# An attention block's key stage, turned to token-major: joint projection and an fp32 weighted sum

## The chip, the cores and the metric
The kernel runs on 8 cores of one Trainium2 chip, one image of a batch of 8 on each core, the same program everywhere and no exchange between cores. The metric is the time of one execution in microseconds, that of the slowest core.

## The reference
For one image x of 256 channels and N = 128 x 128 = 16384 positions ("tokens") two layers are computed. Layer 0 is linear attention on a group-normalised x, layer 1 a 1x1 convolution whose weights adapt to the image; only layer 0 is touched here.

```python
xn = group_norm(x, 32 groups)                      # no affine part
q, k, v = split(qkv_w @ xn)                        # 4 heads of 32, 16384 tokens
q = softmax(q, over the 32 of a head) * 32**-0.5
k = softmax(k, over all tokens)
context = k @ v.T / N                              # 32 x 32 a head
y = conv_w @ (context.T @ q) + conv_b
x = x + gamma * instance_norm(y) + beta
x = x + adaptive_conv1x1(group_norm(x))            # layer 1
```

## The kernel before
x stays in SBUF as `x_sb` [128, 32 chunks, 2 halves of the channels, 512 tokens]. The program is written by engine: each engine has its own list of instructions, in an order written out by hand, and the lists meet in semaphores (`wait_ge`, `then_inc`). There are four stages.

Statistics (0 to 62 us): x is loaded, VectorE and ScalarE take sums for the group norm, whose scale RR is folded into the projection weights `wqk`; a small product gives the mean's share of q as a bias (`qbias`, L782).

The key stage (62 to 264 us) goes over 32 chunks of 512 tokens, g = 0 to 31. Matrix products keep precision by splitting a factor into a high part in fp32r and a low part (the rest): `xhl` holds both parts of x, `wqk` both of the weights, and `PARTS` lists the three products (high high, high low, low high). For each chunk:
- ScalarE writes the high part of x (`high`, L484), VectorE the low part (`low`, L953; GpSimd for chunks 0 and 1, L372).
- TensorE projects keys and queries (`product_k`, `product_q`, L709), weights stationary, 512 tokens moving, so that channels lie on partitions. 
- VectorE takes the keys' maximum of the chunk (`maximum_k`, L1020) and the running one (L1024), ScalarE the exponential with it as bias (L516). The four 128x128 tiles go back through TensorE to put tokens on partitions (`transpose_k`, L727), and are split into high and low (L530 ScalarE, L1058 VectorE).
- The host also passes x by tokens (`x_tok`); SP loads a chunk into `xt`, ScalarE (L536) and GpSimd (L391, `low_tokens`) split it. `product_S` (L759 to L761) sums x over tokens with the exponentials as weights, in 12 matmuls of 256 or 258 columns (two columns of ones give the sum of the weights), and VectorE adds that to `acc`, scaled by `alpha`, the change of the running maximum (`accumulate`, L1053).
- The queries are copied with their bias (L542), transposed (`transpose_q`, L727), and go through the softmax over 32: maximum L1032, shift L1037, exponential L546, sum L1043, reciprocal L1047, scaling on GpSimd (`scale_q`, L398), split (L552 and L403). TensorE adds their Gram matrix (`gram_matrix`, L768) and transposes them back (`transpose_back`, L747); ScalarE copies that (L558) and SP spills it to HBM (`spill`, L274).

The last chunk's weighted sum is one of true fp32 operands (L817), without a split. A short passage then forms the context, the output product MT and the variance of y from the Gram matrix (L823 to L871). The mixing stage (264 to 314 us, `mixed`, L854) multiplies the spilled queries, and the layer 1 stage (to 427 us, L933) does the second convolution.

TensorE's list in the key stage, for one g: transpose_k(g-1), product_k(g), transpose_back(g-2), product_q(g), product_S(g-1), gram_matrix(g-2), transpose_q(g). VectorE's: low_e(g-1) L1058, maximum_k(g), sums_q(g-1), low(g+1), accumulate(g-1), shift_q(g). SP loads tokens two chunks ahead, when `low_tokens` has freed the buffer.

Of the kernel before, what the change touches and what calls it, by code (L numbers as in the profile page):

```python
# [25 lines left out]
def block_program(nc, x, x_tok, qkv_t, conv_t, vecs_in, w1_t, se1_t, se_w, out):  # L26
# [38 lines left out]
    with ctx:  # L65
# [3 lines left out]
        def sem(name):  # L69
# [24 lines left out]
        e_k = work[:, 0:2 * T].rearrange("p (u n) -> p u n", u=2)  # L94
        e_tok = e_k[:, NCH % 2, :].rearrange("p (t c) -> p t c", t=NT)
# [9 lines left out]
        xt = sb("xt", [P, 2, NT * C])  # L105
        xt_v = xt[:, :, :].rearrange("p u (t c) -> p u t c", t=NT)
# [52 lines left out]
        raw_slots = [xt[:, 0, :].rearrange("p (c n) -> p c n", c=2), raw_slots[0],  # L159
                     xt[:, 1, :].rearrange("p (c n) -> p c n", c=2)] + raw_slots[1:]  # L160
# [7 lines left out]
                xt[:, :, :].rearrange("p u c -> p (u c)").rearrange("p (j o) -> p j o", j=J // 2)]  # L168
# [19 lines left out]
        def final(n, o, cols):  # L188
# [4 lines left out]
        ps_qbias, ps_vbias = PS[:, 4, 0:1], PS[:, 5, 0:P]  # L193
# [16 lines left out]
        xh_ready, xl_ready = sem("xh_ready"), sem("xl_ready")  # L210
        k_ps, negmax_ready, ek_ready, alpha_ready = (sem(n) for n in ("k_ps", "negmax_ready", "ek_ready", "alpha_ready"))
        eT_ps, eh_ready, el_ready, S_ps, acc_done = (sem(n) for n in ("eT_ps", "eh_ready", "el_ready", "S_ps", "acc_done"))
        xth_ready, xtl_ready = sem("xth_ready"), sem("xtl_ready")
        qc_ps, qc_sb, qt_ps, q_shift = (sem(n) for n in ("qc_ps", "qc_sb", "qt_ps", "q_shift"))
# [28 lines left out]
        def mix_high_ready(engine, n):  # L243

            engine.wait_ge(q_in[raw_slot[n]], 16 * raw_use[n])
            if n >= 3:
                engine.wait_ge(ring_full, NH * (n - 2))
            elif n == 0:
                engine.wait_ge(qc_ps, NCH)
            elif n == 1:  # L250
                engine.wait_ge(S_ps, NCH - 1)
            else:
                engine.wait_ge(gram_ps, NCH - 1)

        @block.sync
        def _(sp):
# [9 lines left out]
            def load_tokens(g):  # L266
                u = g % 2
                if g >= 2:
                    sp.wait_ge(xtl_ready, g - 1)
                sp.dma_start(xt_v[:, u, :, :], x_tok[g]).then_inc(xt_in[u], 16)  # L270
# [11 lines left out]
            def load_se(h, k):  # L282
                js = slice(k * (J // SE_PIECES), (k + 1) * (J // SE_PIECES))
                dst = se_0 if h == 0 else xt[:, :, :].rearrange("p u c -> p (u c)").rearrange("p (j o) -> p j o", j=J // 2)
                off = 0 if h == 0 else J // 2
                sp.dma_start(dst[:, js.start - off:js.stop - off, :], se_w[h][:, js, :]).then_inc(se_in[h], 16)
# [19 lines left out]
            sp.wait_ge(qc_ps, NCH - 1)  # L306
            load_queries(0)
            spill(NCH - 3)
            sp.wait_ge(xtl_ready, NCH - 1)
            load_queries(1)  # L310
            sp.wait_ge(qt_ps, NCH)
            load_queries(2)
# [32 lines left out]
        def _(pool):  # L345
# [24 lines left out]
            for g in range(2):  # L370
                pool.wait_ge(xh_ready, g + 1)
                gp.tensor_tensor(xhl[:, g, 1, :, :], x_sb[:, g, :, :], xhl[:, g, 0, :, :].bitcast(F32),  # L372
                                 ALU.subtract).then_inc(xl_ready, 1)
# [15 lines left out]
            def low_tokens(g):  # L389
                pool.wait_ge(xth_ready, g + 1)  # L390
                gp.tensor_tensor(xt_hl[:, :, S1C:S1C + C], xt_v[:, g % 2, :, :], xt_hl[:, :, 0:C].bitcast(F32),  # L391
                                 ALU.subtract).then_inc(xtl_ready, 1)

# [17 lines left out]
            scale_q(NCH - 2)  # L411
            low_q(NCH - 2)
# [58 lines left out]
        def _(act):  # L471
# [6 lines left out]
            sc.activation(xt_hl[:, :, C:S1C], ones[:, 0:NT * (S1C - C)].rearrange("p (t c) -> p t c", t=NT), ACT.Copy)  # L478


            def high(g):
                if g >= 2:
                    act.wait_ge(qc_ps, g - 1)
                sc.activation(xhl[:, g % 2, 0, :, :], x_sb[:, g, :, :], ACT.Copy).then_inc(xh_ready, 1)  # L484

            act.wait_ge(x_in[0], 16)
            for g in range(2):
                high(g)
            act.wait_ge(shift_ready, 1)
            for n, c in enumerate(SIDE):  # L490
                for k in range(2):
                    if c + k < NCH - 8:
                        act.wait_ge(x_in[(c + k) // 2], 16)
                    else:
# [4 lines left out]
                              bias=side_shift[:, 0:1], accum_out=side_sq[:, n:n + 1]).then_inc(side_sums, 1)  # L499
            act.wait_ge(xgvar_ps, 1)  # L500
# [4 lines left out]
            for w in (1, 0):  # L505
                cols = slice(w * HID, (w + 1) * HID)
                for h in range(NH):
                    sc.activation(wqk[:, 0, h, cols], wT[:, h, cols], ACT.Copy, scale=RR[:, h:h + 1]).then_inc(wh_ready, 1)  # L508


            def exp_k(g):
                u = g % 2
                act.wait_ge(negmax_ready, g + 1)
                if g >= 2:
                    act.wait_ge(eT_ps, g - 1)
                sc.activation(e_k[:, u, :], ps_k[u], ACT.Exp, bias=shifts[:, (g + 1) % 3, 0:1],  # L516
                              accum_out=k_sum[:, :] if g == NCH - 1 else None).then_inc(ek_ready, 1)
# [7 lines left out]

            def copy_eT(g):
                act.wait_ge(eT_ps, g + 1)
                if g >= 1:
                    act.wait_ge(S_ps, g)
                sc.activation(e_hl[:, :, 0, :], ps_eT.rearrange("p (t c) -> p t c", t=NT), ACT.Copy).then_inc(eh_ready, 1)  # L530

            def high_tokens(g):
                act.wait_ge(xt_in[g % 2], 16 * (g // 2 + 1))
                if g >= 1:
                    act.wait_ge(S_ps, g)
# [691 lines left out]
```

## Time and profile before

| what | value |
|---|---|
| time, median of 2 runs | 428.79 us (427.96 to 429.63) |
| profiled execution, its own time | 428.66 us |
| its span on the slowest core (6) | 426.9 us |
| spans of the 8 cores | 422.5 to 426.9 us |
| statistics / key stage with passage / mixing / layer 1 | 62 / 202 / 50 / 113 us |

The span runs from the first to the last instruction on the core; the execution's time has some 2 us around it. The stages are told apart by the lines that run on TensorE (L709, L854, L888 on). A stage's time is set by the engine whose list has no gaps there.

### The profile page before, as it was taken

Reading aid. Unit: us, or ns where it says so; the run is one execution under the profiler, and the core shown is the slowest. Engines: PE = TensorE matmul, PEld = TensorE weight load, DVE = VectorE, ACT = ScalarE, POOL = GpSimd, SP = SyncE. Lnnn points to the kernel's source line nnn. Section 1 sums busy time; section 2 is a strip of 40 time slices with the busy share of each in tenths; the row PEclk is TensorE's granted clock in tenths of the full one; section 3 lists DMA queues with packets and bytes.
Section 4 is the critical chain, followed back from the end, with each engine's and each line's share of the span. In section 5 each row is a group of like instructions: output and inputs, shape, how many; then the busy total and the mean of one; then the engine's idle time right before and its main releaser. Section 6 shows DMA issues by size and latency. Waiting matters only on the chain.

```text
span 426.9 us, 6110 instructions; the slowest of 8 cores (422.5 to 426.9 us)
## 1 busy us (share of the span) xinstructions
PE 366.3 (86%) x2046; PEld 317.0 (74%) x2046; DVE 318.2 (75%) x528; ACT 275.4 (64%) x491; POOL 266.1 (62%) x184
## 2 busy tenths in 40 slices
PE   0000099999999999999999999999999999999996
PEld 0000087889998899889998887888887888888885
DVE  3677676988888888888888874888854676676764
ACT  0300627899999999999999985798963443344430
POOL 2400002998888988899888975999944443443431
PEclk9999999999999999999999999988889888888888
DMA  7999956334433444334443458685931434434434
GB/s 207 316 346 341 335 190 161 107 117 148 149 124 116 132 147 144 111 118 149 148 124 120 129 148 242 220 293 155 201 73 51 190 154 164 182 147 182 164 155 190
DMA packets 24928, 73.57 MB, mean 172 GB/s; under 512 B 2624, under 2 KB 3008, under 8 KB 24640
## 3 DMA queue, kind: packets, MB, share of 16 engines
q1 hardware_dynamic: 24896, 73.17, 52.5%
q8 instruction: 17, 0.28, 0.3%
q14 instruction: 15, 0.12, 0.1%
HBM read 47.99 MB, written 26.21 MB: 174 GB/s over the span
## 4 chain that ended last, share of the span: by engine, by line
PE 83%; SPq 7%; DMA 5%; DVE 2%; ACT 1%; issue 1%; DVEq 0%; POOL 0%; ACTq 0%
PE PS L933 23%; PE PS L709 20%; PE PS L854 12%; SPq L259 7%; PE PS L727 6%; DMA x_sb<-x 5%; PE PS L759 3%; PE PS L768 3%; PE PS L760 3%; PE PS L761 3%; PE PS L747 3%; PE PS L684 2%; PE PS L911 1%; PE PS L817 0%; ACT work L542 0%
## 5 line engine op out<-in xcount | busy, mean ns | idle before, releaser
L709 PE MATMUL PS<-xhl,wqk 128*128 128x512 f32 x384 | 104.7, 408 | 0.3 <-ACT wqk L508 0.3
L933 PE MATMUL PS<-xhl,e_hl 128*128 128x512 f32 (+1 forms) x378 | 96.8, 425 | 0.0
L933 PEld LDWEIGHTS PS<-xhl,e_hl 128*128 128x128 f32 x378 | 80.5, 215 | 16.1
L462 POOL TENSOR_TENSOR xhl<-x_sb,xhl 128x512 fp32r<-128x512 f32 x32 | 41.5, 1299 | 62.6 <-ACT xhl L662 56.8
L391 POOL TENSOR_TENSOR xt_hl<-xt,xt_hl 128x1024 fp32r<-128x1024 f32 x31 | 68.4, 2205 | 14.8 <-ACT xt_hl L536 14.8
L709 PEld LDWEIGHTS PS<-xhl,wqk 128*128 128x128 f32 x384 | 67.5, 189 | 12.0 <-issue 0.5
L662 ACT ACTIVATE xhl<-x_sb 128x512 fp32r<-128x512 f32 x62 | 39.0, 632 | 56.6 <-PE PS L933 56.6
L398 POOL TENSOR_TENSOR work<-work,bn 128x512 f32<-128x512 f32 x32 | 58.4, 1827 | 21.4 <-DVE bn L1047 21.4
L1184 DVE SCALAR_TENSOR_TENSOR x_sb<-PS,sm,x_sb 128x512 f32<-128x512 f32 (+1 forms) x65 | 48.0, 742 | 30.8 <-PE PS L933 29.7
L687 PE MATMUL PS<-sm,group 128*128 128x2 f32 x2 | 0.6, 349 | 54.0 <-DVE sm L979 54.0
L970 DVE BATCH_NORM_STATS2 bn<-x_sb 128x6 f32<-128x512 f32 x56 | 34.9, 682 | 15.5 <-DMA x_sb<-x 15.5
L1134 DVE SCALAR_TENSOR_TENSOR x_sb<-PS,sm,x_sb 128x1024 f32<-128x1024 f32 x30 | 38.5, 1284 | 7.7 <-PE PS L854 7.2
L536 ACT ACTIVATE xt_hl<-xt 128x1024 fp32r<-128x1024 f32 x31 | 32.9, 1063 | 13.5 <-PE PS L761 13.4
L403 POOL TENSOR_TENSOR qhl<-work,qhl 128x512 fp32r<-128x512 f32 x31 | 40.1, 1294 | 0.9 <-ACT qhl L552 0.9
L687 PEld LDWEIGHTS PS<-sm,group 128*128 128x128 f32 x2 | 0.5, 313 | 53.9 <-issue 53.9
L953 DVE TENSOR_TENSOR xhl<-x_sb,xhl 128x1024 fp32r<-128x1024 f32 x30 | 35.4, 1180 | 3.0 <-ACT xhl L484 3.0
L629 ACT ACTIVATE wide<-x_sb,sm 128x1024 bf16<-128x1024 f32 x31 | 35.2, 1137 | 1.4 <-DVE x_sb L1134 1.0
L759 PE MATMUL PS<-xt_hl,e_hl 128*128 128x258 f32 x124 | 35.3, 285 | 0.2 <-issue 0.2
L760 PE MATMUL PS<-xt_hl,e_hl 128*128 128x256 f32 x124 | 35.0, 282 | 0.0
L761 PE MATMUL PS<-xt_hl,e_hl 128*128 128x258 f32 x124 | 34.8, 280 | 0.0
L727 PE MATMUL PS<-ident,work 128*128 128x128 f32 x256 | 33.3, 272 | 0.6 <-DVE work L1037 0.6
L484 ACT ACTIVATE xhl<-x_sb 128x1024 fp32r<-128x1024 f32 x32 | 33.2, 1041 | 0.0
(217 smaller groups left out, 728.4 us busy)
## 6 DMA issues: line engine op xcount, KB each, us to landing
xt<-x_tok SPq DMA_DIRECT2D x32, 512.0 KB, 3.9
x<-x_sb SPq DMA_DIRECT2D x31, 512.0 KB, 2.6
x_sb<-x SPq DMA_DIRECT2D x12, 1024.0 KB, 21.8
q_dram<-work SPq DMA_DIRECT2D x32, 256.0 KB, 2.3
work<-q_dram SPq DMA_DIRECT2D x9, 512.0 KB, 6.3
x_sb<-x SPq DMA_DIRECT2D x7, 512.0 KB, 20.6
xt<-q_dram SPq DMA_DIRECT2D x6, 512.0 KB, 5.4
work<-se_w SPq DMA_DIRECT2D x4, 512.0 KB, 6.5
```

Of the source, the lines that this page charges most:

```text
L391: gp.tensor_tensor(xt_hl[:, :, S1C:S1C + C], xt_v[:, g % 2, :, :], xt_hl[:, :, 0:C].bitcast(F32), ALU.subtract).then_inc(xtl_ready, 1)
L398: gp.tensor_tensor(q4, q4, qinv[:, u, :].rearrange("p (t e) -> p t e", e=HEADS)[:, :, :, None] .to_broadcast([P, NT, HEADS, DH]), ALU.mult ...
L403: gp.tensor_tensor(qhl_tok[:, g % 2, :, 1, :], q_tok[:, g % 2, :, :], qhl_tok[:, g % 2, :, 0, :].bitcast(F32), ALU.subtract).then_inc(ql_r ...
L462: gp.tensor_tensor(xhl[:, b, 1, h, :], x_sb[:, n, h, :], xhl[:, b, 0, h, :].bitcast(F32), ALU.subtract).then_inc(x1l_pool, 1)
L709: last = mm(dst, wqk[:, a, h, w * HID:(w + 1) * HID], xhl[:, g % 2, b, h, :], start=(n == 0), stop=(n == len(PARTS) * NH - 1))
L727: last = transpose(dst[:, t * P:(t + 1) * P], src[:, t * P:(t + 1) * P], ident[:, :])
L759: mm(ps_S, e_hl[:, t, 0, :], high, start=(t == 0), stop=False)
L760: mm(ps_S[:, 0:C], e_hl[:, t, 0, :], low, start=False, stop=False)
L761: last = mm(ps_S, e_hl[:, t, 1, :], high, start=False, stop=(t == NT - 1))
L854: last = mm(mix_ring[n % 2 * NH + h][:, c, :], MThl[:, a, h * P:(h + 1) * P], q_pairs[n][:, c, b, :], start=(m == 0), stop=(m == len(PARTS ...
L933: last = mm(final(n, o, cols), WS[:, a, h, o * P:(o + 1) * P], parts[:, b, h, cols], start=(h == 0 and m == 0), stop=(h == NH - 1 and m == ...
L1184: v_.scalar_tensor_tensor(x_sb[:, n, o, cols], final(n, o, cols), DD[:, o:o + 1], x_sb[:, n, o, cols], ALU.add, ALU.add).then_inc(ring_use ...
```

## The change
Keys and queries of a chunk are projected together, with x stationary (four tiles of 128 tokens) and the 256 columns of weights moving, so the result has tokens on partitions and needs no forward transposes. The maximum of keys is then over partitions: VectorE takes it over the four tiles (`maximum_k`, out [128, 128]), TensorE transposes it (`transpose_max`), VectorE reduces the row and forms the running maximum (`running_max`), TensorE spreads it to a row on all partitions (`row_of_max`), ScalarE copies it (`copy_row`), VectorE adds it to the keys (`shift_k`), ScalarE takes the exponential. The weighted sum uses fp32 operands as they are, in 4 matmuls of 258 columns a chunk; the splits of the tokens and of the exponentials go. The high part of x is written centred (bias NM = minus the group mean), in two halves, and both low halves are formed on VectorE with one instruction each; `qbias` goes. Tokens are loaded into rows with two ones behind each 256 values. The last chunk takes the same path as the others.

```diff
+        ps_qk = [PS[:, 2 * u:2 * u + 2, :].rearrange("p b (t c) -> p (b t) c", c=2 * HID) for u in range(2)]
+        ps_q, ps_k = ([ps[:, :, w * HID:(w + 1) * HID] for ps in ps_qk] for w in range(2))
+        ps_qT, ps_kmax, ps_krow = PS[:, 4, :], PS[:, 7, 2 * P:3 * P], PS[:, 7, 3 * P:4 * P]
...
             for g in range(NCH - 2):
+                load_tokens(g + 2)
                 if g >= 1:
                     spill(g - 1)
-                load_tokens(g + 2)
...
-            low_tokens(0)
-            for g in range(NCH - 2):
+            for g in range(NCH - 1):
                 scale_q(g)
-                low_tokens(g + 1)
                 low_q(g)
...
+            def high(g, h):
+                if g >= 2:
+                    act.wait_ge(qk_ps, g - 1)
+                sc.activation(xhl[:, g % 2, 0, h, :], x_sb[:, g, h, :], ACT.Identity, bias=NM[:, h:h + 1]).then_inc(xh_ready, 1)
...
+            def exp_k(g):
+                u = g % 2
+                act.wait_ge(k_shift, g + 1)
+                sc.activation(e_tok[:, u, :, :], e_tok[:, u, :, :], ACT.Exp).then_inc(ek_ready, 1)
...
+            def copy_row(g):
+                act.wait_ge(krow_ps, g + 1)
+                sc.activation(k_row, ps_krow, ACT.Copy).then_inc(krow_ready, 1)
...
             for g in range(NCH - 1):
+                if g + 2 < NCH:
+                    high(g + 2, 0)
+                    high(g + 2, 1)
                 if g >= 1:
+                    high_q(g - 1)
...
+                copy_row(g)
+                exp_q(g)
+                exp_k(g)
+                rescale(g)
+                if g >= 2:
+                    copy_qT(g - 2)
...
+            def project(g):
+                if g >= 1:
+                    pe.wait_ge(xl_dve, NH * (g + 1))
                 if g >= 2:
+                    pe.wait_ge(q_shift, g - 1)
+                    pe.wait_ge(k_shift, g - 1)
                 for t in range(NT):
...
+                            last = mm(ps_qk[g % 2][:, t, :], xhl[:, g % 2, b, h, t * P:(t + 1) * P], wqk[:, a, h, :],
+                                      start=(n == 0), stop=(n == len(PARTS) * NH - 1))
...
+            def transpose_max(g):
+                pe.wait_ge(kmax_ready, g + 1)
+                transpose(ps_kmax, k_max, ident[:, :]).then_inc(kmax_ps, 1)
+
+            def row_of_max(g):
+                pe.wait_ge(negmax_ready, g + 1)
+                transpose(ps_krow, shifts[:, (g + 1) % 3, 0:1].to_broadcast([P, P]), ident[:, :]).then_inc(krow_ps, 1)
...
+            def product_S(g, tiles=range(NT)):
+                pe.wait_ge(ek_ready, g + 1)
+                pe.wait_ge(xt_in[g % 2], 16 * (g // 2 + 1))
...
+                for t in tiles:
+                    last = mm(ps_S[g], e_tok[:, g % 2, t, :], xt_v[:, g % 2, t, :], start=(t == 0), stop=(t == NT - 1))
...
+            project(0)
...
+            transpose_max(0)
+            project(1)
+            row_of_max(0)
+            transpose_max(1)
+            product_S(0, range(NT - 1))
+            row_of_max(1)
+            product_S(0, range(NT - 1, NT))
+            for g in range(2, NCH - 1):
+                project(g)
+                gram_matrix(g - 2)
+                transpose_back(g - 2)
+                transpose_max(g)
+                product_S(g - 1, range(NT - 1))
+                row_of_max(g)
+                product_S(g - 1, range(NT - 1, NT))
+
+
+            project(NCH - 1)
             transpose_back(NCH - 3)
             gram_matrix(NCH - 3)
+            transpose_max(NCH - 1)
+            product_S(NCH - 2, range(NT // 2))
+            row_of_max(NCH - 1)
+            product_S(NCH - 2, range(NT // 2, NT))
+            product_S(NCH - 1)
             transpose_back(NCH - 2)
...
+            def low_half(g, h):
+                v_.scalar_tensor_tensor(xhl[:, g % 2, 1, h, :], x_sb[:, g, h, :], NM[:, h:h + 1],
+                                        xhl[:, g % 2, 0, h, :].bitcast(F32), ALU.add, ALU.subtract).then_inc(xl_dve, 1)
...
             def maximum_k(g):
+                dve.wait_ge(qk_ps, g + 1)
+                v_.tensor_reduce(k_max, ps_k[g % 2].rearrange("p t c -> p c t"), axis=AXX, op=ALU.max).then_inc(kmax_ready, 1)
...
+            def maximum_q(g):
+                v_.tensor_reduce(qm4, heads_of(ps_q[g % 2]), axis=AXX, op=ALU.max)
+
+            def running_max(g):
+                dve.wait_ge(kmax_ps, g + 1)
+                v_.tensor_reduce(shifts[:, g % 3, 1:2], ps_kmax, axis=AXX, op=ALU.max, negate=True)
                 dve.drain()
                 if g >= 2:
                     dve.wait_ge(alpha_ready, g - 1)
                 v_.tensor_reduce(shifts[:, (g + 1) % 3, 0:1], shifts[:, g % 3, :], axis=AXX, op=ALU.min)\
                   .then_inc(negmax_ready, 1)
 
+            def shift_k(g):
+                dve.wait_ge(krow_ready, g + 1)
+                if g >= 2:
+                    dve.wait_ge(S_ps, g - 1)
+                v_.tensor_tensor(e_tok[:, g % 2, :, :], ps_k[g % 2], k_row[:, None, :].to_broadcast([P, NT, P]),
+                                 ALU.add).then_inc(k_shift, 1)
...
+            low(1)
             for g in range(NCH - 1):
                 maximum_k(g)
+                maximum_q(g)
+                running_max(g)
+                shift_q(g)
+                shift_k(g)
+                if g + 2 < NCH:
+                    low(g + 2)
+                sums_q(g)
                 if g >= 1:
                     accumulate(g - 1)
```

## Rows read from the trace of the kernel before

**Rows 1.** The page, busy time (share of the span) and instructions of each engine

```profile
PE 366.3 (86%) x2046; PEld 317.0 (74%) x2046; DVE 318.2 (75%) x528; ACT 275.4 (64%) x491; POOL 266.1 (62%) x184
```

**Rows 2.** Chain of waits, 200 to 212 us: start us, us, what

```profile
203.79 0.12 PE PS L759
...
205.22 0.47 PE PS L768 x4
205.69 0.87 PE PS L727 x8
206.56 1.40 PE PS L709 x6
207.96 0.44 PE PS L747 x4
208.40 1.39 PE PS L709 x6
```

**Rows 3.** Timeline of VectorE, one cycle: start us, us, instruction [idle before]

```profile
201.84 0.69 DVE L1058 TENSOR_TENSOR e_hl<-PS,e_hl 128x512 fp32r<-128x512 f32 x1 [0.15 <-ACT e_hl L530]
202.45 0.68 DVE L1020 TENSOR_REDUCE shifts<-PS 128x1 f32<-128x512 f32 x1
203.20 0.15 DVE L1024 TENSOR_REDUCE shifts<-shifts 128x1 f32<-128x2 f32 x1
203.28 0.68 DVE L1043 TENSOR_REDUCE qsum<-work 128x16 f32<-128x512 f32 x1
204.03 0.25 DVE L1047 RECIPROCAL bn<-qsum 128x16 f32<-128x16 f32 x1
204.19 1.16 DVE L953 TENSOR_TENSOR xhl<-x_sb,xhl 128x1024 fp32r<-128x1024 f32 x1
205.27 0.47 DVE L1053 SCALAR_TENSOR_TENSOR acc<-acc,alpha,PS 128x258 f32<-128x258 f32 x1
206.16 0.69 DVE L1032 TENSOR_REDUCE qm<-PS 128x16 f32<-128x512 f32 x1 [0.42 <-PE PS L727]
```

**Rows 4.** Timeline of TensorE at the end of the key stage

```profile
255.46 1.97 PE L817 MATMUL PS<-xt,work 128*128 128x256 f32 x8 [0.67 <-DVE acc L1053]
257.26 0.60 PE L747 MATMUL PS<-ident,work 128*128 128x128 f32 x4
258.09 0.30 PE L823 MATMUL PS<-ident,acc 128*128 128x128 f32 x1 [0.23 <-DVE acc L1096]
```

**Rows 5.** Groups of VectorE's instructions by form: busy us, mean ns | idle before

```profile
L1184 DVE SCALAR_TENSOR_TENSOR x_sb<-PS,sm,x_sb 128x512 f32<-128x512 f32 x63 | 47.1, 750 | 30.6 <-PE PS L933 29.5
...
L962 DVE TENSOR_REDUCE spots<-ident 128x8 f32<-128x128 f32 x4 | 1.2, 372 | 2.9 <-POOLq L367 2.9
...
L1114 DVE TENSOR_REDUCE mu<-bn 128x1 f32<-128x32 f32 x1 | 0.2, 176 | 0.0
```

**Rows 6.** Groups of ScalarE's instructions, whole span

```profile
L546 ACT ACTIVATE work<-work 128x512 f32<-128x512 f32 x32 | 19.9, 622 | 0.6 <-DVE work L1089 0.6
...
L577 ACT ACTIVATE vbias<-PS 128x128 f32<-128x128 f32 x1 | 0.3, 267 | 0.0
```

**Rows 7.** Windows in key and mixing stage: PE, PEld, DVE, ACT, POOL busy, PEclk, DMA

```profile
180.00:242.00 62.00, 62.00 (x420) 56.20 (x419) 53.13 (x93) 56.76 (x104) 55.29 (x31) 1.00 0.43 137
...
280.00:290.00 10.00, 10.00 (x40) 8.32 (x39) 8.07 (x7) 8.58 (x15) 9.84 (x7) 0.81 0.84 279
```

**Rows 8.** Timeline of VectorE at the end of the statistics

```profile
60.21 0.15 DVE L991 TENSOR_SCALAR sm<-PS 128x2 f32<-128x2 f32 x1
```

**Rows 9.** Timelines of VectorE, then TensorE, from the key stage into mixing

```profile
250.01 0.69 DVE L1020 TENSOR_REDUCE shifts<-PS 128x1 f32<-128x512 f32 x1 [0.32 <-PE PS L709]
...
257.46 0.48 DVE L1096 SCALAR_TENSOR_TENSOR acc<-acc,alpha,PS 128x256 f32<-128x256 f32 x1 [0.84 <-PE PS L817]
...
263.90 3.06 PE L854 MATMUL PS<-xhl,wqk 128*128 128x512 f32 x12
```

**Rows 10.** The line of SP's token loads: time from issue to landing

```profile
DMA to landing us min/median/max: 3.3/3.9/6.1
```

More of the change, by code:

```diff
@@ L477, in _ @@
             sc.activation(sinv[:, :], ones[:, 0:1], ACT.Exp)
[L478 to L488, printed above, removed]
+            for u in range(2):
+                sc.activation(xt_v[:, u, :, C:S1C], ones[:, 0:NT * (S1C - C)].rearrange("p (t c) -> p t c", t=NT), ACT.Copy)
             act.wait_ge(shift_ready, 1)
@@ L698, in _ @@
             ins.then_inc(xgvar_ps, 1)
-            def project(dst, g, w):
-                n = 0
-                for h in range(NH):
-                    if g == 0:
-                        pe.wait_ge(wh_ready, NH * (1 - w) + h + 1)
-                    for a, b in PARTS:
-                        if g == 0 and a == 1:
-                            pe.wait_ge(wl_ready, NH * (1 - w) + h + 1)
-                        last = mm(dst, wqk[:, a, h, w * HID:(w + 1) * HID], xhl[:, g % 2, b, h, :],
-                                  start=(n == 0), stop=(n == len(PARTS) * NH - 1))
-                        n += 1
-                return last
@@ L756, in product_S @@
                     pe.wait_ge(vbias_ready, 1)
-                for t in range(NT):
-                    high, low = xt_hl[:, t, 0:S1C], xt_hl[:, t, S1C:S1C + C]
-                    mm(ps_S, e_hl[:, t, 0, :], high, start=(t == 0), stop=False)
-                    mm(ps_S[:, 0:C], e_hl[:, t, 0, :], low, start=False, stop=False)
-                    last = mm(ps_S, e_hl[:, t, 1, :], high, start=False, stop=(t == NT - 1))
-                last.then_inc(S_ps, 1)
+                for t in tiles:
+                    last = mm(ps_S[g], e_tok[:, g % 2, t, :], xt_v[:, g % 2, t, :], start=(t == 0), stop=(t == NT - 1))
+                if t == NT - 1:
+                    last.then_inc(S_ps, 1)
             def gram_matrix(g):
@@ L803, in _ @@
-            transpose_k(NCH - 2)
-            product_k(NCH - 1)
-            product_q(NCH - 1)
+            project(0)
+            pe.wait_ge(spread_ready, 1)
+            for h in range(NH):
+                ins = mm(ps_vbias, spread[:, h, :], wT[:, h, 2 * HID:3 * HID], start=(h == 0), stop=(h == NH - 1))
+            ins.then_inc(vbias_ps, 1)
+            transpose_max(0)
[3 more added lines that the diff above has]
+            product_S(0, range(NT - 1))
@@ L1087, in _ @@
[L1087 to L1090 removed]
+            maximum_q(NCH - 1)
+            running_max(NCH - 1)
+            shift_k(NCH - 1)
+            shift_q(NCH - 1)
             accumulate(NCH - 2)
             sums_q(NCH - 1)
[L1093 removed]
```

306 lines of the change are left out of this document (80 added, 226 removed).

## Prediction
> **What bounds the kernel now.** I read the busy table first: TensorE is busy 86% of the span, VectorE 75% [rows 1]. That is an average over four stages, so I next read the chain of waits inside the key stage. It stays on TensorE and repeats itself every 6.00 us, once for each of the 32 chunks. One cycle [rows 2] is: 12 matmuls of the key-weighted sum of x from 203.79 to 205.22 (1.43 us, 0.119 each), 4 for the Gram matrix (0.47, 0.1175 each, 256 columns), 8 transposes (0.87, 0.109 each), 6 projection matmuls (1.40, 512 columns), 4 transposes back (0.44), 6 more projections (1.39). Sum 6.00. TensorE has no gap and 1.00 of its full clock [rows 7]. The timeline of VectorE in the same stretch [rows 3] shows the runner-up: nine instructions, a cycle of 6.00 us of which some 5.4 are work and their start distances, and a wait of 0.42 ahead of L1032. So VectorE may take about 0.5 us more before it leads, if nothing makes it wait inside its list.
>
> **TensorE after the change.** Projection: 24 matmuls with x as weights and 256 columns in place of 12 with 512; at the Gram matrix's 0.1175 they take 2.82 instead of 2.79. The eight forward transposes go (-0.87), two single ones come (the column of maxima, the row of the running maximum: +0.22). Gram and back transposes stay (0.91). The weighted sum becomes 4 true fp32 matmuls. The trace has just these in its last chunk: L817, eight records for four of 256 columns, from 255.46 to the next group at 257.26 [rows 4], 0.45 each, 1.81 for four of 258 columns. New sum: 2.82 + 0.91 + 0.22 + 1.81 = 5.76, so TensorE alone would win 0.24 us a cycle.
>
> **The new ring of waits.** I follow one cycle from s, the start of maximum_k(g) on VectorE. For a 512-wide instruction with PSUM input I use 0.68 to 0.69 of duration and 0.60 to the next start [rows 3].
> - maximum_k now reduces over the four token tiles, so neighbouring reads are 256 elements apart. The trace has no such read of PSUM. Bounds: 0.68, the contiguous reduce L1020 [rows 3]; above, the one strided reduce, L962 (128 elements read 8 apart) takes 372 ns, where the contiguous L1114 takes 176 ns for 32 [rows 5]. L1114 and L1020 lie on one line, 0.14 fixed and 1.05 ns an element; L962 then has 0.23 for 128 elements, 1.8 ns each, which makes 1.06 for 512 elements. L962 has the right pattern in the wrong memory (SBUF), L1020 the right memory in the wrong pattern; each differs in one respect, so I take the middle, 0.87.
> - The column must be transposed: 0.15 from VectorE's end to TensorE's start, as between L1096 (ends 257.94) and L823 (starts 258.09) [rows 4, 9]. Meanwhile maximum_q and the running maximum are worked off and cost the ring nothing: the row isn't asked for before the three tiles below are done, which takes longer.
> - Behind this transpose (0.11) TensorE has three tiles of product_S(g-1), 1.36, ahead of row_of_max(g). Then the row's transpose, 0.30 to its end (L823, [rows 4]), 0.04, ScalarE's copy of 128x128, 0.27 as L577 [rows 6], 0.04.
> - Only then may shift_k start: s + 0.87 + 0.15 + 0.11 + 1.36 + 0.30 + 0.35 = s + 3.14. VectorE has finished shift_q about 0.6 us before (0.79 + 0.60 + 0.44 for the two maxima and the running one, the last an estimate from L1114 and L1024, + 0.69 = 2.52); it stands still with low(g+2), sums_q(g) and accumulate(g-1) queued behind the waiting instruction.
> - From there VectorE works without a wait: shift_k 0.60, the two low halves, sums_q 0.75 + 0.16, accumulate 0.39. The low halves are scalar_tensor_tensor now, 512 wide each. L1184 takes 750 ns for that with a PSUM input [rows 5]; a start distance of 0.66 each, 1.32 in all. From below, L953 does both halves as plain subtraction in 1.08 [rows 3]; I take 1.32, since the new instruction has L1184's operation. Sum 3.22.
> The ring closes at 6.36 us. With the two ends of maximum_k it is 6.17 and 6.55. TensorE would be ready sooner (5.76), and waits some 0.6 us in each cycle for the column of maxima. ScalarE loses the token copies and two PSUM copies and has time; GpSimd loses low_tokens. Nothing is won by that, as neither is in the ring; it also hides the order of its list: high_q(g-1) stands ahead of copy_row(g) but has its input about 1.5 us earlier.
>
> A page speaks against this change. What the trace shows is L962's 372 ns [rows 5]. The Trainium skill, "SBUF — State Buffer", section "Door 1: The DMA port swizzle", says that reads crossing to a new 16-byte line each time pay a penalty, and that PSUM's lines are 8 bytes. By this rule maximum_k stands at its upper end and the ring at 6.55; by L1020's row the ring stands at 6.17. The trace agrees for SBUF; no row shows PSUM.
>
> **Start.** The projection's first chunk now waits for a centred x. NM is written at 60.36 [rows 8]; then VectorE has small instructions to about 60.9, a 512-wide half of the high part (0.6), two low halves (1.32), two low weights of 256 (0.8), so to 63.7; TensorE still has three quarters of the chunk and a bit: its end, and s of chunk 0, about 66.3.  The chunks 0 and 1 aren't overlapped (project(1) stands between the column and the row), which puts s of chunk 2 at 80.1: 66.3 + 1.13 + 2.82 (project(1)) + 0.65 (row, copy) + 2.83 (the list without accumulate) = 73.7, and 6.36 more.
>
> **End.** 28 cycles of 6.36 bring s of chunk 30 to 258.2. Its list has no low parts, so TensorE leads: 1.02 + 0.11 + 1.36 + 0.11 + 0.45 + 2.82 + 0.17 = 6.04, s of chunk 31 at 264.2, against L1020's 250.01 before [rows 9]. Then 1.13 to the transpose's end, two tiles 0.90, row and copy 0.65, shift_k 0.69, a ScalarE still occupied by copy_qT and exp_k (to 4.03, from 0.62 an exponential [rows 6]), last weighted sum 4.19 to 6.17, accumulate to 6.69. Before, L1096 ended at 257.94 and the mixing stage (L854) began at 263.90, 5.96 later [rows 9]; this passage keeps its instructions. L854 would start at 264.2 + 6.69 + 5.96 = 276.9, against 263.90: +13.0 us. The stages behind are the same instructions at the same clock. The token loads now write pieces of 1 KB instead of 4; they land in 3.3 to 6.1 us [rows 10] and have nearly two cycles less 2 us (over 10), so I count them at nothing; uncovered, each microsecond beyond 10 is half a microsecond a cycle.
>
> The profiled execution took 428.66 us with a span of 426.9 (1.8 lie around it), 0.13 under the median 428.79. Forecast 428.66 + 13.0 = 441.7 us. With the two ends of maximum_k, worked through in the same way, it is 435.5 and 447.7.
>
> **Rivals.**
> - *maximum_k at its upper end.* A reduce of PSUM across tiles could cost what L962 costs in SBUF, 1.8 ns an element. The ring then is 6.55, and the time 447.7. For it: L962. Against it: no PSUM row shows it.
> - *TensorE leads (not slower).* If the row came without VectorE standing still, the cycle would be TensorE's own 5.76. It decides in front of shift_k: 0.6 us must vanish from the ring. For it: VectorE's list without the wait is 0.60 + 0.60 + 0.44 + 0.60 + 3.22 = 5.46, at most 5.84. Against it: row_of_max is behind three tiles in program order. s of chunk 31 at about 246.7, L854 at 259.2: -4.7, 424 us.
> - *The fp32 matmuls bring the clock down.* In the mixing stage, where TensorE is as full as before, the granted clock is 0.81 (between its levels of 1.2 and 2.4 GHz), in the key stage 1.00 [rows 7]. If the new stage fell to 0.81, TensorE's 5.76 would be 7.1 and lead: 29 x 7.1 from 80, some 35 us more, 463 us. Against it: TensorE has gaps now.
> - *Tokens late.* 1 KB pieces landing in 15 us: about 8.5 us a cycle, 500 us. It would take four times the rows' price.
> - *It doesn't do what it says* can't be: every removed instruction is on an engine's list.
>
> **How the numbers follow.** The ring at or below the middle 0.50 (432 to 444.5), the ring with maximum_k at its upper end 0.30 (444.5 to 451), TensorE leads 0.13, clock 0.05, tokens late 0.02. The range 429 to 451 leaves out the last three. A measurement tells about 2% (8.6 us) from no change: the border above is 437.4. Of the first case 0.24 lie below it. Same is thus 0.24 plus 0.08 of TensorE's case, 0.32; faster 0.05 of TensorE's case, which takes a start shorter than I have it; slower 0.26 + 0.30 + 0.07 = 0.63.
>
> **What would show it.** A cycle near 6.36 in the key stage; VectorE's shift_k waiting for ScalarE's copy_row, about 0.6 us each time; TensorE waiting at the first transpose for maximum_k; maximum_k between 0.68 and 1.06; fp32 tiles at 0.45; clock 1.00. It is wrong if the chain of waits in the key stage stays on TensorE, if maximum_k lies outside its bounds, if the low halves take less than 1.08 or over 1.5 together, or if the passage into the mixing stage is no longer about 6 us.

## The result and the profile after

| what | before | after |
|---|---|---|
| time, median | 428.21 us (10 runs) | 433.32 us (431.47 to 434.83, 11 runs) |
| ratio to before | 1 | 1.0113 (95% interval 1.0087 to 1.0138) |
| profiled execution, span | 428.66, 426.9 us | 433.6, 431.9 us (core 3) |
| s of chunk 0 (first maximum_k) | 64.52 us | 66.49 us |
| s of chunk 2 (third maximum_k) | 76.38 us | 81.05 us |
| cycle of the key stage, mean of chunks 2 to 30 | 6.00 us | 6.026 us |
| s of chunk 31 | 250.01 us | 255.61 us |
| start of mixing | 263.90 us | 269.35 us |

The change costs 1.1%, some 5 us, which is small but clear of the noise; the forecast was 441.7. The rows of single moments are those of the slowest core, 6 before and 3 after. In the experiments e5 to e8 below, the cores of one or both dies ran at a lower granted clock in most executions, so only cycles and the spans of the cores above 0.97 of the full clock, here called undisturbed, are read from them.

The loads of ScalarE and GpSimd fell as expected. The page's busy line, against [rows 1], has ScalarE down by 48 us and GpSimd by 97, VectorE up by 10 and TensorE unchanged:

```profile
PE 366.2 (85%) x2110; PEld 318.8 (74%) x2110; DVE 328.4 (76%) x594; ACT 226.9 (53%) x455; POOL 169.1 (39%) x151
```

The chain of waits, 200 to 213 us, one cycle (start us, us, what), against [rows 2]. Before, every piece was TensorE's. Now the chain goes through the first transpose (L670), three tiles (L692), the row (L674), ScalarE's copy (L521), shift_k (L963), the low halves (L868), sums_q (L976), accumulate (L986) and maximum_k (L940), back to L670 at 208.33, 6.02 us after 202.31. The piece marked DVEq L977 is the time in which the first of the two low halves runs:

```profile
202.31 0.33 PE PS L670
202.64 1.32 PE PS L692 x6
203.95 0.12 PE PS L674
...
204.10 0.29 ACT gram L521
...
204.41 0.69 DVE work L963
205.10 0.66 DVEq L977
205.76 0.66 DVE xhl L868
206.43 0.59 DVE qsum L976
...
207.26 0.42 DVE acc L986
207.68 0.61 DVE ctxm L940
...
208.33 0.33 PE PS L670
```

VectorE's timeline in the same stretch answers to [rows 3]. L940, the reduce across tiles, takes 0.68, no more than L948 with neighbouring reads. Ahead of L963 stands the wait that the forecast named, 0.49 us:

```profile
201.57 0.68 DVE L940 TENSOR_REDUCE ctxm<-PS 128x128 f32<-128x512 f32 x1
202.17 0.68 DVE L948 TENSOR_REDUCE qm<-PS 128x16 f32<-128x512 f32 x1
...
203.23 0.69 DVE L970 TENSOR_TENSOR work<-PS,qm 128x512 f32<-128x512 f32 x1
204.41 0.69 DVE L963 TENSOR_TENSOR work<-PS,gram 128x512 f32<-128x512 f32 x1 [0.49 <-ACT gram L521]
205.02 1.41 DVE L868 SCALAR_TENSOR_TENSOR xhl<-x_sb,sm,xhl 128x512 fp32r<-128x512 f32 x2
```

So the ring leads, but its cycle is only 0.026 us longer than the old one: 28 cycles make 0.7 of the 5.6 us that chunk 31 is late, and the cycle of chunk 30 another 0.2 (5.84 against 5.63). The other 4.7 are there at chunk 2, that is, in the filling of the pipeline: 2.0 at s of chunk 0, and 2.7 between chunks 0 and 2. TensorE's timeline of it:

```profile
67.32 3.12 PE L663 MATMUL PS<-wqk,xhl 128*128 128x256 f32 x24
70.28 0.27 PE L674 MATMUL PS<-ident,shifts 128*128 128x128 f32 x1
74.44 0.47 PE L670 MATMUL PS<-ident,ctxm 128*128 128x128 f32 x1 [3.88 <-DVE ctxm L940]
74.70 2.71 PE L692 MATMUL PS<-xt,work 128*128 128x258 f32 x6
```

The row of chunk 0 (L674) stands behind project(1), so shift_k(0) and the whole list of VectorE behind it start only at 70.90, and TensorE stands still for 3.88 us. After this idle time the next three tiles take 2.71 instead of 1.48 us. The windows view (busy time and count of PE, PEld, DVE, ACT and POOL, then the granted clock) grants 0.75 of full speed from 70.6 to 77 us; of this stretch it is 0.50, the 1.2 GHz level, from 74.4 to 77, where the tiles run.

```profile
70.60:77.00 6.40, 2.56 (x7) 2.10 (x8) 5.02 (x10) 3.45 (x7) 2.31 (x2) 0.75 0.05 20
```

### The profile page after: what moved, and what is told of

Its sections match the earlier page's. It is cut to its first block, busy times and chain, and to the rows that moved or that the text cites. A ratio compares the mean times of both kernels' runs of the same rounds, so it can differ in the third digit from the quotient of the medians.

```text
span 431.9 us, 6087 instructions; the slowest of 8 cores (425.3 to 431.9 us)
## 1 busy us (share of the span) xinstructions
PE 366.2 (85%) x2110; PEld 318.8 (74%) x2110; DVE 328.4 (76%) x594; ACT 226.9 (53%) x455; POOL 169.1 (39%) x151
## 4 chain that ended last, share of the span: by engine, by line
PE 67%; DVE 13%; SPq 8%; DMA 6%; DVEq 3%; issue 2%; ACT 1%
PE PS L849 22%; PE PS L771 12%; PE PS L692 11%; PE PS L663 11%; SPq L257 8%; DMA x_sb<-x 4%; DVE xhl L868 3%; DVE work L963 3%; DVEq L977 2%; PE PS L670 2%; DVE ctxm L940 2%; DVE qsum L976 2%; PE PS L700 2%; DMA xt<-q_dram 2%; PE PS L681 2%
## 5 line engine op out<-in xcount | busy, mean ns | idle before, releaser
L663 PE MATMUL PS<-wqk,xhl 128*128 128x256 f32 x768 | 103.4, 290 | 0.4 <-ACT wqk L489 0.4
L663 PEld LDWEIGHTS PS<-wqk,xhl 128*128 128x128 f32 x768 | 96.5, 188 | 2.5 <-ACT wqk L489 0.5
L849 PE MATMUL PS<-xhl,ws 128*128 128x512 f32 (+1 forms) x378 | 93.0, 413 | 0.0
L849 PEld LDWEIGHTS PS<-xhl,ws 128*128 128x128 f32 x378 | 77.4, 207 | 15.5
L386 POOL TENSOR_TENSOR work<-work,bn 128x512 f32<-128x512 f32 x32 | 33.6, 1049 | 107.8 <-DVE bn L980 107.8
L692 PE MATMUL PS<-xt,work 128*128 128x258 f32 x256 | 66.1, 388 | 0.9 <-ACT work L494 0.9
L479 ACT ACTIVATE xhl<-x_sb,sm 128x512 fp32r<-128x512 f32 x63 | 42.1, 715 | 34.5 <-PE PS L663 27.4
L692 PEld LDWEIGHTS PS<-xt,work 128*128 128x128 f32 x256 | 44.4, 193 | 7.7 <-ACT work L494 1.3
L391 POOL TENSOR_TENSOR qhl<-work,qhl 128x512 fp32r<-128x512 f32 x31 | 39.4, 1271 | 26.6 <-ACT qhl L511 26.6
L890 DVE BATCH_NORM_STATS2 bn<-x_sb 128x6 f32<-128x512 f32 x56 | 34.9, 682 | 15.7 <-DMA x_sb<-x 15.6
L1046 DVE SCALAR_TENSOR_TENSOR x_sb<-PS,sm,x_sb 128x1024 f32<-128x1024 f32 x30 | 38.5, 1284 | 10.1 <-PE PS L771 9.8
L868 DVE SCALAR_TENSOR_TENSOR xhl<-x_sb,sm,xhl 128x512 fp32r<-128x512 f32 x64 | 45.0, 744 | 0.1
L963 DVE TENSOR_TENSOR work<-PS,gram 128x512 f32<-128x512 f32 x32 | 22.1, 692 | 18.9 <-ACT gram L521 18.9
L521 ACT ACTIVATE gram<-PS 128x128 f32<-128x128 f32 x32 | 8.9, 278 | 31.3 <-PE PS L674 31.3
L940 DVE TENSOR_REDUCE ctxm<-PS 128x128 f32<-128x512 f32 x32 | 21.8, 682 | 1.5 <-PE PS L663 1.5
```

Source lines behind the costliest of these rows:

```text
L391: gp.tensor_tensor(qhl_tok[:, g % 2, :, 1, :], q_tok[:, g % 2, :, :], qhl_tok[:, g % 2, :, 0, :].bitcast(F32), ALU.subtract).then_inc(ql_r ...
L479: sc.activation(xhl[:, g % 2, 0, h, :], x_sb[:, g, h, :], ACT.Identity, bias=NM[:, h:h + 1]).then_inc(xh_ready, 1)
L663: last = mm(ps_qk[g % 2][:, t, :], xhl[:, g % 2, b, h, t * P:(t + 1) * P], wqk[:, a, h, :], start=(n == 0), stop=(n == len(PARTS) * NH - 1))
L692: last = mm(ps_S[g], e_tok[:, g % 2, t, :], xt_v[:, g % 2, t, :], start=(t == 0), stop=(t == NT - 1))
L849: last = mm(final(n, o, cols), WS[:, a, h, o * P:(o + 1) * P], parts[:, b, h, cols], start=(h == 0 and m == 0), stop=(h == NH - 1 and m == ...
L868: v_.scalar_tensor_tensor(xhl[:, g % 2, 1, h, :], x_sb[:, g, h, :], NM[:, h:h + 1], xhl[:, g % 2, 0, h, :].bitcast(F32), ALU.add, ALU.subt ...
```

## The experiments

Absolute times differ from chip to chip: e1 to e4 ran on one chip and e9 to e12 on another, and both granted about 0.99 of the full clock over the span, where the kernel before takes 414.7 and 416.2 us. The ratio to before on the same chip, and the cycle in the trace, are what is compared. The changed kernel itself was run again on the second of them, with a ratio of 1.0115 (e9). For e5 to e8, on a third chip, the kernel before has a median of 411.35 us on its undisturbed cores.

**e1, the row behind two tiles**

```diff
-                product_S(g - 1, range(NT - 1))
+                product_S(g - 1, range(NT - 2))
                 row_of_max(g)
-                product_S(g - 1, range(NT - 1, NT))
+                product_S(g - 1, range(NT - 2, NT))
```

> The row of the maximum goes behind two tiles of the weighted sum instead of three. Ring theory (the changed kernel's key stage is led by a ring: maximum_k, its transpose, three tiles 1.32 us, row, copy, shift_k, VectorE's list; 6.02 us, in which TensorE idles 0.20 ahead of the first transpose): the ring shortens by one tile (0.44) to 5.58, TensorE's own list of 5.82 takes the lead, 29 cycles x 0.20 = 5.8 us less than the changed kernel's 433.3, so 427.5. Rival (TensorE already sets the cycle and the idle time is a trace artefact): no change, 433.3.

Measured: ratio 1.0023 (1.0007 to 1.004), mean cycle 5.893. The chain of waits is on TensorE without a gap:

```profile
199.84 0.20 PE PS L670
200.04 0.88 PE PS L692 x4
200.92 0.14 PE PS L674
201.06 0.89 PE PS L692 x4
201.95 2.87 PE PS L663 x24
204.82 0.47 PE PS L700 x4
205.30 0.44 PE PS L681 x4
205.73 0.20 PE PS L670
```

The ring theory holds: one tile's place in TensorE's order moves the leader. The gain is 28 x 0.13 = 3.7 us, not 5.8, since TensorE's own list is 5.89 and not 5.82; from 1.0115 to 1.0023 the ratio gives 3.8.

**e2, the first low half into VectorE's wait**

```diff
-            def low(g):
-                for h in range(NH):
+            def low(g, halves=range(NH)):
+                for h in halves:
...
                 shift_q(g)
+                if g + 2 < NCH:
+                    low(g + 2, range(1))
                 shift_k(g)
                 if g + 2 < NCH:
-                    low(g + 2)
+                    low(g + 2, range(1, NH))
```

> The first low half is moved ahead of shift_k, into VectorE's wait of 0.49 us. Ring theory: shift_k starts 0.17 later but 0.66 less stands behind it, ring 5.53, TensorE leads with 5.82, some 427.5 us, the same as with the earlier row although nothing of TensorE's list is touched. Rival (the order on TensorE alone decides): no change or slower by 0.17 a cycle, 433 to 438.

Measured: ratio 1.0094 (1.0061 to 1.0126), cycles of 6.17 and 5.87 us in turn, mean 6.018. A miss: every second cycle is 0.16 shorter than the changed kernel's, but the others are 0.14 longer, and the mean stays. VectorE's timeline in a long one, and GpSimd's beside it:

```profile
202.24 1.47 DVE L868 SCALAR_TENSOR_TENSOR xhl<-x_sb,sm,xhl 128x512 fp32r<-128x512 f32 x1
203.63 0.68 DVE L963 TENSOR_TENSOR work<-PS,gram 128x512 f32<-128x512 f32 x1
```

```profile
201.89 1.27 POOL L391 TENSOR_TENSOR qhl<-work,qhl 128x512 fp32r<-128x512 f32 x1 [1.04 <-ACT qhl L511]
```

The expectation counted the length of the wait, and not what runs beside it. The half takes 1.47 instead of 0.74 us while GpSimd's low_q (L391) is under way, which ends at 203.16, about 0.55 before it. In the short cycle that follows, low_q starts 0.65 us ahead of the half instead of 0.35, the half takes 1.17, and again it ends 0.55 after low_q (209.58 and 209.03). e11 tests whether that is the cause.

**e11, the edit of e2 and a short low_q on GpSimd**

It leaves out the low part of three of the four tiles of the queries.

```diff
-                gp.tensor_tensor(qhl_tok[:, g % 2, :, 1, :], q_tok[:, g % 2, :, :], qhl_tok[:, g % 2, :, 0, :].bitcast(F32),
+                ts = slice(0, NT if g < 2 else 1)
+                gp.tensor_tensor(qhl_tok[:, g % 2, ts, 1, :], q_tok[:, g % 2, ts, :], qhl_tok[:, g % 2, ts, 0, :].bitcast(F32),
                                  ALU.subtract).then_inc(ql_ready, 1)
```

> As e2, but from chunk 2 on GpSimd's low_q works on one of the four tiles only (it leaves the low part of three tiles of the queries as it was), so it takes some 0.4 us instead of 1.27. Theory (the early low half of e2 stood behind GpSimd's low_q: 1.47 us instead of 0.74): the early half takes 0.74, TensorE leads with 5.89, ratio 1.002. Rival (the half itself is slow where ScalarE writes the other half): 1.47 us stays, ratio 1.009.

Measured: ratio 0.9978 (0.9963 to 0.9993), mean cycle 5.861. VectorE's timeline has the half at 0.74, and no wait is left ahead of shift_k. VectorE waits only at the end of its list, 0.32 us ahead of maximum_k, now for TensorE:

```profile
202.68 0.74 DVE L869 SCALAR_TENSOR_TENSOR xhl<-x_sb,sm,xhl 128x512 fp32r<-128x512 f32 x1
203.33 0.68 DVE L964 TENSOR_TENSOR work<-PS,gram 128x512 f32<-128x512 f32 x1
203.94 0.74 DVE L869 SCALAR_TENSOR_TENSOR xhl<-x_sb,sm,xhl 128x512 fp32r<-128x512 f32 x1
```

So it was low_q: with its time cut from 1.27 to 0.46 us the half is back at its own length. The ring can be shortened from VectorE's side as well, with nothing of TensorE's list touched, and TensorE then leads with 5.84 to 5.86.

**e3, a copy added in the ring, and e5, the same copy outside it**

First e3, in copy_row, then e5, in high_q (`spare` is a part of `xt_hl` that nothing else uses in the key stage):

```diff
                 act.wait_ge(krow_ps, g + 1)
+                sc.activation(spare, ps_krow, ACT.Copy)
                 sc.activation(k_row, ps_krow, ACT.Copy).then_inc(krow_ready, 1)
```

```diff
+                sc.activation(spare, q_tok[:, g % 2, 0, :], ACT.Copy)
                 sc.activation(qhl_tok[:, g % 2, :, 0, :], q_tok[:, g % 2, :, :], ACT.Copy).then_inc(qh_ready, 1)
```

> ScalarE's copy of the row is preceded by a second, idle copy of the same size (0.28 us, 0.17 to the next start). Ring theory: each of some 30 cycles is longer by 0.17 to 0.28, so 438 to 442 us. Rival (TensorE leads, 0.2 us slack): 433 to 435.

> ScalarE gets an idle copy of the same size as in e3, but ahead of high_q, where its list waits anyway. Ring theory: off the ring, no change, 433.3 us. Rival (any work on ScalarE costs the stage time, since the copy of the row is queued behind it): as much as e3, 438 or more.

Measured: e3 ratio 1.0236 (1.0213 to 1.026), mean cycle 6.194, that is 0.17 more in each, 28 x 0.17 = 4.7 us. e5: its maximum_k starts at 200.23 and 206.26 on an undisturbed core, cycle 6.03, unchanged:

```profile
200.23 0.69 DVE L942 TENSOR_REDUCE ctxm<-PS 128x128 f32<-128x512 f32 x1
206.26 0.68 DVE L942 TENSOR_REDUCE ctxm<-PS 128x128 f32<-128x512 f32 x1
```

Its undisturbed cores have a median of 415.8 us, 1.1% over before, as the changed kernel has. The same 0.28 us of ScalarE costs a full start distance where the ring passes, and nothing 1.5 us earlier in the same list. ScalarE's busy share of 53% in the changed kernel says nothing of this.

**e4, the row of chunk 0 ahead of project(1)**

```diff
             transpose_max(0)
+            row_of_max(0)
             project(1)
-            row_of_max(0)
```

> The row of chunk 0 goes ahead of project(1). Theory that the loss comes from the fill (the second chunk's start on VectorE is at 73.75 us because shift_k(0) waits 2.1 us for project(1), and TensorE then stands still for 3.9 us): shift_k(0) starts about 2 us earlier, and the first product_S is no longer at the lower clock (6 records in 2.71 us instead of 1.48), together 2 to 3.5 us less, 430 to 431. Rival (the ring catches up whatever the fill costs): 433.3.

Measured: ratio 1.0023 (1.0006 to 1.004), mean cycle 6.025 as before. From maximum_k of chunk 0 to that of chunk 2 it is 76.42 - 65.16 = 11.26 us instead of 81.05 - 66.49 = 14.56, 3.3 less:

```profile
65.16 0.69 DVE L940 TENSOR_REDUCE ctxm<-PS 128x128 f32<-128x512 f32 x1 [0.43 <-PE PS L663]
...
76.42 0.69 DVE L940 TENSOR_REDUCE ctxm<-PS 128x128 f32<-128x512 f32 x1
```

In e4 it is 11.26 on all eight cores, in the changed kernel between 14.6 and 15.9. TensorE now stands still for 1.00 us only, and the first three tiles take 1.48 us. Moving one small matmul at the start of the stage is worth as much as 28 shorter cycles in e1.

**e6, mix_high(1) behind the copies of MT**

```diff
-            mix_high(1)
-
             act.wait_ge(mt_ps, 1)
             sc.activation(MT[:, :], ps_mt, ACT.Copy).then_inc(mt_ready, 1)
             copy_qT(NCH - 1)
             sc.activation(MThl[:, 0, :], ps_mt, ACT.Copy).then_inc(mth_ready, 1)
+            mix_high(1)
```

> mix_high(1), which waits for a spilled pair of queries until 265.2 us, goes behind the copies of MT on ScalarE. Theory (the passage takes 7.4 us instead of 6.0 because the copy of MT is queued behind that wait): 0.9 to 1.3 us less, about 432.2. Rival (the mixing stage waits for mix_high(1) anyway): no change.

The changed kernel's chain of waits at the end of the key stage shows the reason; the load that SP may issue only when the weighted sum of chunk 30 is done lands 6.62 us later, and ScalarE's copy of MT is queued behind the instruction that waits for it:

```profile
258.63 6.62 DMA xt<-q_dram
265.24 0.02 issue
265.26 0.88 ACT xt_hl L550
266.14 0.09 issue
266.23 0.38 ACT MT L562
```

From the transpose of acc to the start of mixing the changed kernel takes 5.8 to 7.4 us, depending on the core (7.21 on core 3), and 5.6 to 8.2 in e9; the kernel before takes 5.81 on every core. In e6 it is 5.65 to 5.91 on the undisturbed cores 0 to 5. So this wait is a cause of the delay. It is not the only one: e10 below has the same edit, and there the passage takes 5.65 to 6.71 us; on its core with 6.71 ScalarE's list waits for the load of the first pair (mix_high(0)), which lands 7.66 us after its issue. What the edit is worth for the whole time could not be told apart here (median of undisturbed cores 415.7, and e5's 415.8 beside it).

**e7, only the weighted sum changed in the kernel before, and e8, only the width of the projection**

First e7, in product_S (the low parts are left out there), then e8, around the loops over h and PARTS in project:

```diff
-                    high, low = xt_hl[:, t, 0:S1C], xt_hl[:, t, S1C:S1C + C]
-                    mm(ps_S, e_hl[:, t, 0, :], high, start=(t == 0), stop=False)
-                    mm(ps_S[:, 0:C], e_hl[:, t, 0, :], low, start=False, stop=False)
-                    last = mm(ps_S, e_hl[:, t, 1, :], high, start=False, stop=(t == NT - 1))
+                    high = xt_hl[:, t, 0:S1C].bitcast(F32)
+                    last = mm(ps_S, e_hl[:, t, 0, :].bitcast(F32), high, start=(t == 0), stop=(t == NT - 1))
```

```diff
+                for half in (slice(0, T // 2), slice(T // 2, T)):
...
-                        last = mm(dst, wqk[:, a, h, w * HID:(w + 1) * HID], xhl[:, g % 2, b, h, :],
+                            last = mm(dst[:, half], wqk[:, a, h, w * HID:(w + 1) * HID], xhl[:, g % 2, b, h, half],
```

> The kernel before with only the weighted sum changed to 4 fp32 matmuls on the high parts; it leaves out the low parts' products. TensorE leads there without a gap: 1.43 us of 12 matmuls become 4 x 0.44 = 1.76, the cycle 6.33, 31 x 0.33 = 10 us more than before, about 438.5 (ratio 1.024). Rival (fp32 matmuls in the middle of the stage are no dearer than the split ones): ratio 1.00.

> The kernel before with each projection matmul of 512 columns cut into two of 256, twice the weight loads. By the Gram matrix's 0.1175 for 256 columns: 24 take 2.82 instead of 2.79, 1 us in all, ratio 1.002. Rival (the weight loads show, as 24 records of the changed kernel seem to take 3.07 us): 32 x 0.28 = 9 us more, ratio 1.02.

Measured in the chain of waits of e7: the four fp32 matmuls (L759) take 1.74 us where the twelve took 1.43, and the cycle is 206.43 - 200.12 = 6.31:

```profile
200.12 1.40 PE PS L709 x6
...
203.35 1.74 PE PS L759 x8
205.09 0.47 PE PS L766 x4
205.56 0.87 PE PS L727 x8
206.43 1.40 PE PS L709 x6
```

In e8 a group of 12 matmuls of 256 columns takes 1.43 us, where 6 of 512 took 1.40 or 1.39:

```profile
202.04 1.43 PE PS L710 x12
...
203.91 1.43 PE PS L710 x12
```

The two groups make 0.07 of e8's cycle, which is 6.10 as a whole, 0.10 over before: three times what was expected of it, and a third of the rival's 0.28. The undisturbed cores have medians of 420.2 (e7) and 414.1 us (e8), 8.9 and 2.8 over before, as 29 cycles of 0.31 and of 0.10 more would give. So fp32 alone would have cost 0.31 us a cycle and the narrow matmuls 0.10; the eight transposes that go (0.87) pay for these and for the two that come. Adding up, 6.00 + 0.31 + 0.10 - 0.87 + 0.34 (L670 and L674, 0.20 and 0.14 in e1) = 5.88, beside the 5.86 and 5.89 that e11 and e1 have for the whole list.

**e9, the changed kernel again, and e10, the edits of e1, e4 and e6 together**

> The changed kernel unaltered, for the same chip as the two below. Ring cycle 6.02 on every core, 5 us over before whatever the clock of the mixing stage is, so a ratio of 1.012 if that stage runs at full clock. Rival (the loss comes from a lower clock in the stages behind): ratio 1.00 on a chip that grants them 0.99.

> Row behind two tiles, the row of chunk 0 ahead of project(1), mix_high(1) behind the copies of MT, together. Theory: the three losses lie one behind the other, 3.9 + 3.3 + up to 1.3 us come off the changed kernel, 7 to 8.5 us, so 2 to 3.5 us under before, ratio 0.992 to 0.995. Rival (the gains of e1 and e4 are one and the same): ratio about 1.00.

Measured: e9 1.0115 (1.0092 to 1.0139), mean cycle 6.025. The higher clock changes the time and not the loss. e10: ratio 0.9913 (0.988 to 0.9946), mean cycle 5.892, and from chunk 0 to chunk 2 it is 79.07 - 67.81 = 11.26 us. It is 2.0% under the changed kernel and, at 0.9%, the only version that leaves out nothing and is faster than before. The gains of e1 and e4 do add up.

**e12, reduces of maximum with and without a distance, in SBUF and PSUM**

```diff
+            v_.memset(work[:, 0:T], 1.0)
+            v_.memset(PS[:, 7, :], 1.0)
+            dve.drain()
+            for k, src in enumerate((work[:, 0:T], PS[:, 7, :])):
+                v_.tensor_reduce(vbias[:, 24 * k:24 * k + 16], src.rearrange("p (a d) -> p a d", d=DH), axis=AXX, op=ALU.max)
+                v_.tensor_reduce(vbias[:, 24 * k + 16:24 * k + 24], src.rearrange("p (j i) -> p i j", i=JS), axis=AXX, op=ALU.max)
+                v_.tensor_reduce(MT[:, P * k:P * (k + 1)], src.rearrange("p (t c) -> p c t", t=NT), axis=AXX, op=ALU.max)
+            v_.tensor_reduce(vbias[:, 48:56], ident[:, :].rearrange("p (j i) -> p j i", i=16), axis=AXX, op=ALU.max)
+            v_.tensor_reduce(vbias[:, 56:64], ident[:, :].rearrange("p (j i) -> p i j", i=JS), axis=AXX, op=ALU.max)
```

> Eight reduces of maximum are added on VectorE while it waits for the first x: 512 elements, in SBUF and in PSUM, each with neighbours (32 inner), with a distance of 8 (64 inner) and across four tiles (4 inner, distance 128), and 128 elements of ident with neighbours and with a distance of 8. If the distance costs (my reading of L962 in the prediction), the strided ones take 1.0 us for 512 elements; if not, all of 512 take 0.68 and the 0.37 us for 128 elements has another cause, so the neighbouring one takes it too.

VectorE's groups by form in that kernel, 0 to 14 us (busy us, mean ns). L888 reads neighbours, L889 with a distance of 8, L890 across tiles; L891 and L892 are the 128 elements:

```profile
L889 DVE TENSOR_REDUCE vbias<-work 128x8 f32<-128x512 f32 x1 | 1.1, 1056 | 0.0
L890 DVE TENSOR_REDUCE MT<-work 128x128 f32<-128x512 f32 x1 | 1.0, 1005 | 0.0
L888 DVE TENSOR_REDUCE vbias<-work 128x16 f32<-128x512 f32 x1 | 0.7, 686 | 0.1
L888 DVE TENSOR_REDUCE vbias<-PS 128x16 f32<-128x512 f32 x1 | 0.7, 679 | 0.0
L890 DVE TENSOR_REDUCE MT<-PS 128x128 f32<-128x512 f32 x1 | 0.7, 679 | 0.0
L889 DVE TENSOR_REDUCE vbias<-PS 128x8 f32<-128x512 f32 x1 | 0.7, 677 | 0.0
...
L892 DVE TENSOR_REDUCE vbias<-ident 128x8 f32<-128x128 f32 x1 | 0.4, 368 | 0.0
L891 DVE TENSOR_REDUCE vbias<-ident 128x8 f32<-128x128 f32 x1 | 0.3, 274 | 0.0
```

Neither of the two expectations is met as it stands. In SBUF the distance of 8 costs just what I had worked out from L962 (1.06 us), in PSUM a distance costs nothing.

## Why the prediction was wrong

The sign was right and the range of 429 to 451 held the result; the size was wrong, and so was the place of the loss. The forecast was 3.0% more, the measured ratio 1.1% more. The step that failed is the length of the ring, 6.36 us against 6.026, 28 times, and in it first of all the term of maximum_k. The ring does lead, but it costs next to nothing over before: of the 14.2 us that chunk 31 was forecast to be late, 10.1 were the ring's and 3.7 the filling's, and measured are 0.7 and 4.7 of 5.6. The time also lies below 437.4, the forecast's border to "same", to which it gave 0.32 and to "slower" 0.63. Taken through to the start of mixing (forecast 276.9, measured 269.35):

| step of the prediction | forecast | measured | difference at the end |
|---|---|---|---|
| s of chunk 2 | 80.1 | 81.05 | +0.95 |
| 28 cycles | 6.36 | 6.026 | -9.35 |
| cycle of chunk 30 | 6.04 | 5.84 | -0.20 |
| from s of chunk 31 to mixing | 12.7 | 13.74 | +1.04 |

- *maximum_k, the term that was mis-sized:* taken at 0.87, measured 0.68. That is 0.19 of the 0.33 a cycle, 5.3 us of the 9.4. I had bounds of 0.68 and 1.06 and put the value in the middle, which neither of the two rows spoke for. The lower end alone gave 435.5. The Trainium skill, "SBUF — State Buffer", section "Door 1: The DMA port swizzle", says that each access that crosses to a new 16-byte line of SBUF pays a penalty, and that PSUM patterns that are not contiguous slow matmuls down. The trace agrees for SBUF (1056 and 1005 ns against 686, e12). I carried the rule over to VectorE's reading of PSUM, and there the measurement decides against it: 677 to 679 ns in every pattern. The slowing of matmuls is not tested by any run here.
- *The handovers:* the rest, 0.14 a cycle and 4.1 us, is many small terms, nearly all taken too high: 0.04 to 0.06 from VectorE's end to the transpose instead of 0.15, 1.32 for the tiles instead of 1.36, 0.27 for the row instead of 0.30, 0.33 for accumulate's start distance instead of 0.39. Only the first transpose was taken too low, 0.11 against 0.16 (202.31 to 202.47). In a ring each of them counts 28 times.
- *That a ring leads, and its members:* this held in each of the cycles from chunk 2 to chunk 30, with the wait ahead of shift_k at 0.49 instead of 0.6. e3 and e5 show it by a cost in it and the same cost outside; e1 and e11 by shortening it from two sides.
- *TensorE's own list:* 5.76 was worked out, 5.86 to 5.89 is measured (e11, e1). Two transposes were put at 0.22, the price of two in a series, and cost 0.34, each standing alone; the 24 narrow matmuls take 2.87 in e1 instead of 2.82. The weighted sum at 1.81 was right to 0.05 (1.77 in e1). So the gap between ring and TensorE's list is 0.13 and not 0.6.
- *The filling:* near (+0.95), and by the numbers it is the greater part of the whole loss, 4.7 of 5.6 us at chunk 31, which the text gave three lines. That it came out near is partly luck. s of chunk 1 was forecast at 73.7 and is 73.75, but the cycle behind it takes 7.30 us and not 6.36. The idle TensorE's fall to the lower clock, some 1.2 us of it, was not in the forecast, and the ring that was taken too long hid part of that.
- *The passage:* said to keep its length. It doesn't: ScalarE's copy of MT is queued behind mix_high(1), whose data may now be loaded only after the weighted sum of chunk 30. On core 3 the part up to the transposes of acc takes 6.53 us instead of 6.84, and the part behind them 7.21 instead of 5.81. Counting the instructions and not the transfer that ScalarE's list waits for was the mistake.
- *Token loads in pieces of 1 KB:* costed at nothing, and the page of the profile has 4.2 us to landing instead of 3.9. Nothing on the chain of a cycle waits for them.
- *The clock of the key stage* stayed at 1.00 (82 to 250 us), so the rival on it fell, and so did the one of the late tokens.

## What to carry to other kernels

When a change turns a straight list of one engine into a ring through three, work out the ring's length and the longest single list: the cycle is the greater of the two, and the order inside the lists (how many tiles stand ahead of the row) decides which. Look at the first two turns as closely as at the steady one; here one small matmul out of place at the start cost 3.3 us, as much as a shorter cycle brought in 28 turns. An unknown with two possible prices is two forecasts, not one in the middle.

## What the hardware showed that was not expected

- VectorE's reduce of 512 fp32 elements takes 0.68 us from PSUM whatever the distance between them (1, 8 or 128 in e12, 256 in maximum_k), but from SBUF 0.69 with neighbours, 1.06 with a distance of 8 and 1.00 with 128.
- A VectorE instruction with two SBUF operands took 1.47 or 1.17 instead of 0.74 us when it met GpSimd's low_q (e2), ending 0.55 us after it both times, and 0.74 with a short low_q (e11). The Trainium skill, "SBUF — State Buffer", section "SBUF: two separate sides", says that the two engines share one port pair, which is held for a whole instruction while the other one is blocked, also against a VectorE instruction with two SBUF inputs. The runs agree, and it set e2's two kinds of cycle 0.3 us apart and its mean 0.16 us over e11's.
- The same kernel before took 428.2 us on one chip and 414.7 to 416.2 on two others, whose cores were granted 0.99 instead of 0.95 of the clock over the span. The ratio of the changed kernel hardly moved (1.0113 and 1.0115).
